# An attention and expert-gather kernel: VectorE's selection of the next tile in sixteen pieces, and twelve gather slots for nine

## What was changed

The number of gather buffers goes from nine to twelve, and the scratch that the program sets aside for DMA descriptors becomes 4,096 bytes. The selection becomes eight pieces `top` (one head each), four pieces `best` (the best pairs of two heads) and four pieces `fi` (the expert numbers of two heads), placed after steps 50 to 63; GpSimd waits for one `fi` piece per 16 gathers. The four matmul pieces `sim` and ScalarE's `P1` move to other steps. The small tiles of the selection are halved.

```diff
-NG = 9
+NG = 12
...
-    nc = bass.Bass("TRN2", target_bir_lowering=False)
+    nc = bass.Bass("TRN2", target_bir_lowering=False, dynamic_dma_scratch_size=4096)
...
-    pair = sb("pair", [128, 4 * 64], F32)
-    fs = sb("fs", [128, 32], F32)
...
-    hot = sb("hot", [128, 256], F32)
...
+    pair = sb("pair", [128, 2 * 64], F32)
+    fs = sb("fs", [128, 16], F32)
...
+    hot = sb("hot", [128, 128], F32)
...
     PE_AT = {2: ["xT"], 4: ["K0"], 5: ["K1"], 6: ["Q0"], 7: ["Q1"], 8: ["V0"], 9: ["V1"],
              10: ["qE"], 12: ["sh0"], 13: ["sh1"], 15: ["bi0"], 16: ["bi1"],
              38: ["aoT"], 40: ["out0"], 41: ["out1"], 44: ["xnT"],
-             46: ["P0"], 47: ["P1"], 48: ["P2"], 49: ["P3"],
-             50: ["sim0"], 51: ["sim1"], 52: ["sim2"], 53: ["sim3"]}
+             46: ["P0"], 47: ["P1"], 48: ["P2"], 49: ["sim0"], 50: ["P3"],
+             52: ["sim1"], 54: ["sim2"], 57: ["sim3"]}
     ACT_AT = {0: ["rs0"], 3: ["xT"], 6: ["K"], 8: ["Q"], 11: ["qE"], 14: ["sh"], 17: ["bi"],
-              39: ["aoT"], 42: ["rs1"], 45: ["xnT"], 48: ["P0"], 50: ["P1"]}
+              39: ["aoT"], 42: ["rs1"], 45: ["xnT"], 48: ["P0"], 51: ["P1"]}
     DVE_AT = {0: ["ln"], 1: ["xln"], 10: ["V"], 17: ["bi"], 29: ["av0"], 37: ["av1"], 42: ["h1"], 43: ["xn"],
-              51: ["top0"], 52: ["top1"], 53: ["fi0", "top2"], 54: ["top3"], 55: ["fi1"]}
+              50: ["top0"], 51: ["top1"], 52: ["best0"], 53: ["fi0"], 54: ["top2"], 55: ["top3"],
+             56: ["best1", "top4"], 57: ["fi1"], 58: ["top5"], 59: ["best2"], 60: ["fi2"],
+             61: ["top6"], 62: ["top7"], 63: ["best3", "fi3"]}
...
-                leave(top_ok.at((t, i)), "BA"[i % 2])
+                leave(top_ok.at((t, 2 * i + 1)), "BA"[i % 2])
...
                 q, g = (t, k // GS - 1) if k >= GS else (t - 1, 64 // GS - 1)
-                if k % GS == 0 and q >= 0:
+                if k % GS == 0 and q >= 0 and not (t == NQT and k >= GS):
...
-            elif what in ("top0", "top1", "top2", "top3"):
-                i = int(what[3])
-                src = [psB, psA][i % 2]
-                w.wait_ge(*sim_ok.at((t, i)))
-                for z in range(4):
-                    o = 4 * i + z
-                    m = e.max(out=val[:, 8 * o:8 * o + 8], in_=src[:, 256 * z:256 * (z + 1)])
+            elif what[0:3] == "top":
+                h = int(what[3])
+                src = [psB, psA][h // 2 % 2]
+                w.wait_ge(*sim_ok.at((t, h // 2)))
+                for side in range(2):
+                    o, c0 = 2 * h + side, 512 * (h % 2) + 256 * side
+                    m = e.max(out=val[:, 8 * o:8 * o + 8], in_=src[:, c0:c0 + 256])
                 done(m)
-                for z in range(4):
-                    o = 4 * i + z
+                for side in range(2):
+                    o, c0 = 2 * h + side, 512 * (h % 2) + 256 * side
                     m = e.max_index(out=idx[:, 8 * o:8 * o + 8], in_max=val[:, 8 * o:8 * o + 8],
-                                    in_values=src[:, 256 * z:256 * (z + 1)])
-                m.then_inc(*top_ok.up((t, i)))
+                                    in_values=src[:, c0:c0 + 256])
+                m.then_inc(*top_ok.up((t, h)))
                 w.wait_ge(*top_ok.now())
-            elif what in ("fi0", "fi1"):
-                i = int(what[2])
-                q = t - 2
-                o0 = 64 * i
-                v4 = val[:, o0:o0 + 64].rearrange("p (h s a) -> p h s a", s=2, a=8)
-                f4 = idf[:, o0:o0 + 64].rearrange("p (h s a) -> p h s a", s=2, a=8)
-                e.tensor_copy(idf[:, o0:o0 + 64], idx[:, o0:o0 + 64])
+            elif what[0:4] == "best":
+                i = int(what[4])
+                v4 = val[:, 32 * i:32 * i + 32].rearrange("p (h s a) -> p h s a", s=2, a=8)
+                e.tensor_copy(idf[:, 32 * i:32 * i + 32], idx[:, 32 * i:32 * i + 32])
                 done(e.tensor_tensor(
                     out=pair.rearrange("p (h a b) -> p h a b", a=8, b=8),
-                    in0=v4[:, :, 0, :].unsqueeze(3).to_broadcast([128, 4, 8, 8]),
-                    in1=v4[:, :, 1, :].unsqueeze(2).to_broadcast([128, 4, 8, 8]), op=AO.add))
-                for h in range(4):
+                    in0=v4[:, :, 0, :].unsqueeze(3).to_broadcast([128, 2, 8, 8]),
+                    in1=v4[:, :, 1, :].unsqueeze(2).to_broadcast([128, 2, 8, 8]), op=AO.add))
+                for h in range(2):
                     m = e.max(out=fs[:, 8 * h:8 * h + 8], in_=pair[:, 64 * h:64 * (h + 1)])
                 done(m)
-                for h in range(4):
+                for h in range(2):
                     m = e.max_index(out=pk[:, 8 * h:8 * h + 8], in_max=fs[:, 8 * h:8 * h + 8],
                                     in_values=pair[:, 64 * h:64 * (h + 1)])
                 done(m)
+            elif what[0:2] == "fi":
+                i = int(what[2])
+                q = t - 2
+                wo0 = 64 * (q % 2) + 16 * i
+                f4 = idf[:, 32 * i:32 * i + 32].rearrange("p (h s a) -> p h s a", s=2, a=8)
...
-                wo0 = 64 * (q % 2) + 32 * i
-                done(e.tensor_scalar(out=wall[:, wo0:wo0 + 32], in0=fs[:, :], scalar1=0.0,
+                done(e.tensor_scalar(out=wall[:, wo0:wo0 + 16], in0=fs[:, :], scalar1=0.0,
...
@@ -725,7 +728,7 @@
             for s in range(64):
                 n = 64 * q + s
                 b = n % NG
-                w.wait_ge(*fi_ok.at((q, s // 32)))
+                w.wait_ge(*fi_ok.at((q, s // 16)))
                 if n >= NG:
                     w.wait_ge(*up_ok.at(divmod(n - NG, 64)))
```

More of the change, by code:

```diff
@@ L121, in build_core_program @@
     idf = sb("idf", [128, 16 * 8], F32)
-    pair = sb("pair", [128, 4 * 64], F32)
-    fs = sb("fs", [128, 32], F32)
-    pk = sb("pk", [128, 32], U32)
-    pa = sb("pa", [128, 32], U32)
-    pb = sb("pb", [128, 32], U32)
-    hot = sb("hot", [128, 256], F32)
-    hob = sb("hob", [128, 256], F32)
-    seli = sb("seli", [128, 64], F32)
+    pair = sb("pair", [128, 2 * 64], F32)
+    fs = sb("fs", [128, 16], F32)
+    pk = sb("pk", [128, 16], U32)
+    pa = sb("pa", [128, 16], U32)
+    pb = sb("pb", [128, 16], U32)
+    hot = sb("hot", [128, 128], F32)
+    hob = sb("hob", [128, 128], F32)
+    seli = sb("seli", [128, 32], F32)
     fi = sb("fi", [128, 2 * 64], I32)
@@ L691, in vector @@
                                 op0=AO.bitwise_and)
-                wo0 = 64 * (q % 2) + 32 * i
-                done(e.tensor_scalar(out=wall[:, wo0:wo0 + 32], in0=fs[:, :], scalar1=0.0,
+                done(e.tensor_scalar(out=wall[:, wo0:wo0 + 16], in0=fs[:, :], scalar1=0.0,
                                      scalar2=None, op0=AO.max))
-                eight = iota8[:, :].unsqueeze(1).to_broadcast([128, 32, 8])
+                eight = iota8[:, :].unsqueeze(1).to_broadcast([128, 16, 8])
                 for hot_, at_ in ((hot, pa), (hob, pb)):
                     m = e.tensor_tensor(out=hot_.rearrange("p (c a) -> p c a", a=8),
-                                        in0=at_[:, :].unsqueeze(2).to_broadcast([128, 32, 8]),
+                                        in0=at_[:, :].unsqueeze(2).to_broadcast([128, 16, 8]),
                                         in1=eight, op=AO.is_equal)
@@ L703, in vector @@
                     m = e.tensor_tensor(out=h4, in0=h4,
-                                        in1=f4[:, :, z, :].unsqueeze(2).to_broadcast([128, 4, 8, 8]),
+                                        in1=f4[:, :, z, :].unsqueeze(2).to_broadcast([128, 2, 8, 8]),
                                         op=AO.mult)
@@ L707, in vector @@
                 for z, hot_ in ((0, hot), (1, hob)):
-                    m = e.reduce_sum(out=seli[:, 32 * z:32 * (z + 1)],
+                    m = e.reduce_sum(out=seli[:, 16 * z:16 * (z + 1)],
                                      in_=hot_.rearrange("p (c a) -> p c a", a=8), axis=AX.X)
                 done(m)
-                e.scalar_tensor_tensor(out=fi[:, wo0:wo0 + 32], in0=seli[:, 0:32], scalar=256.0,
-                                       in1=seli[:, 32:64], op0=AO.mult,
+                e.scalar_tensor_tensor(out=fi[:, wo0:wo0 + 16], in0=seli[:, 0:16], scalar=256.0,
+                                       in1=seli[:, 16:32], op0=AO.mult,
                                        op1=AO.add).then_inc(*fi_ok.up((q, i)))
```

## The computation

```python
# x: [4, 4096, 1024] f32, D = 1024
x = x + attn(layernorm(x))     # 16 heads of 64, causal window of 256, relative bias
x = x + peer(layernorm(x))

def peer(x):                   # 8 heads, 256 x 256 = 65,536 experts, 8 of them per head
    xn = rmsnorm(x) * norm_w
    q = (xn @ w_q.T).reshape(b, t, 8, 2, 128)
    sim1 = einsum('bthd,hkd->bthk', q[..., 0, :], keys[:, :, 0, :])   # 256 per head
    sim2 = einsum('bthd,hkd->bthk', q[..., 1, :], keys[:, :, 1, :])
    s1, i1 = top_k(sim1, 8); s2, i2 = top_k(sim2, 8)
    all_sc = (s1[..., :, None] + s2[..., None, :]).reshape(b, t, 8, 64)
    all_idx = (i1[..., :, None] * 256 + i2[..., None, :]).reshape(b, t, 8, 64)
    fs, pk = top_k(all_sc, 8)
    fi = take_along_axis(all_idx, pk, axis=-1)       # 64 experts per token
    hidden = gelu(einsum('btd,bthkd->bthk', xn, expert_down[fi])) * relu(fs)
    return einsum('bthk,bthkd->btd', hidden, expert_up[fi])
```

## Baseline

| | |
|---|---|
| time, median of 3 runs | 3572.71 us (3563.89 to 3587.58) |
| the profiled execution: its time, its span | 3570.59 us, 3568.9 us |
| spans of the 8 cores | 3532.5 to 3568.9 us |
| granted TensorE clock, mean of a core | 0.691 to 0.701 of full speed |
| busy share: PE, DVE, ACT, POOL | 48%, 44%, 52%, 29% |
| moved by DMA (as written) | 573.64 MB, of them 550.57 MB by GpSimd's queue |
| first gather's wait for the first selection | 161.3 us |

### Profiler output for the unedited kernel

The page is one execution under the profiler, slowest core; times in us unless marked ns, Lnnn a source line. Parts: engine busy times, 40 slices in busy tenths (PEclk is TensorE's granted clock), DMA queues, the critical chain, the costliest instruction groups (busy, mean ns, idle before and its releaser), DMA issues.

```text
span 3568.9 us, 38997 instructions; the slowest of 8 cores (3532.5 to 3568.9 us)
## 1 busy us (share of the span) xinstructions
PE 1718.4 (48%) x12144; PEld 954.6 (27%) x12144; DVE 1569.3 (44%) x3519; ACT 1845.4 (52%) x3372; POOL 1024.7 (29%) x1041
## 2 busy tenths in 40 slices
PE   4555444644535355454545535354454545545323
PEld 3332222322323133222322323232222323322100
DVE  1344445353454535445353453535445353444523
ACT  1265464644736455464645646455474745646433
POOL 0023232323323233232323323232322332323332
PEclk9676675767667677676867767677766767767655
DMA  9199998999999999898999999899998989999999
GB/s 182 27 167 168 153 169 144 172 159 164 169 154 170 150 174 170 156 168 153 171 154 173 169 159 168 149 176 174 154 169 158 169 151 176 174 152 169 160 170 167
DMA packets 157453, 573.64 MB, mean 161 GB/s; under 512 B 17856, under 2 KB 19904, under 8 KB 155584
## 3 DMA queue, kind: packets, MB, share of 16 engines
q0 software_dynamic: 149328, 550.57, 93.8%
q1 hardware_dynamic: 7920, 20.59, 1.8%
HBM read 1113.20 MB, written 8.39 MB: 314 GB/s over the span
## 4 chain that ended last, share of the span: by engine, by line
DMA 47%; DVE 17%; PE 14%; issue 12%; ACT 6%; POOL 3%; DVEq 1%; another core or an unknown queue 0%; ACTq 0%; POOLq 0%; SPq 0%
DMA gb<-expd,fi 46%; PE psU L287 7%; POOL gb L731 3%; DVE idx L666 3%; DVE gb L575 3%; ACT gb L479 3%; DVE val L662 2%; PE psA L261 2%; PE psA L435 2%; DVE diag L589 2%; PE psA L343 1%; DVE pk L685 1%; DMA relf<-reld 1%; DVE seli L708 1%; ACT L491 1%
## 5 line engine op out<-in xcount | busy, mean ns | idle before, releaser
L479 ACT ACTIVATE gb<-gb 128x1024 bf16<-128x1024 bf16 x1024 | 1079.5, 1054 | 1411.9 <-DVE gb L575 1393.0
L731 POOL DMA_INDIRECT gb<-expd,fi x1024 | 1017.4, 994 | 2521.1 <-PE psU L287 2145.4
L575 DVE TENSOR_TENSOR gb<-gb,xn 128x1024 bf16<-128x1024 bf16 x1024 | 705.4, 692 | 1613.5 <-DMA gb<-expd,fi 1592.8
L287 PE MATMUL psU<-gb,diag 128*128 128x512 bf16 x2048 | 720.1, 515 | 797.5 <-DVE diag L589 796.1
L287 PEld LDWEIGHTS psU<-gb,diag 128*128 128x128 bf16 x2048 | 234.8, 122 | 1205.4 <-issue 1128.1
L406 PE MATMUL psT<-ident,att 128*128 128x128 bf16 x768 | 86.5, 268 | 246.8 <-ACT att L470 170.3
L589 DVE TENSOR_TENSOR diag<-ident,hw 128x512 bf16<-128x512 bf16 x256 | 177.6, 694 | 42.8 <-DVE hw L580 39.3
L479 ACT ACTIVATION_READ_ACCUMULATOR gb<-gb 128x1 f32 x1024 | 192.1, 188 | 0.0
L261 PE MATMUL psA<-xT,wk 128*128 128x128 bf16 x1152 | 99.6, 266 | 108.1 <-ACT xT L470 108.1
L406 PEld LDWEIGHTS psT<-ident,att 128*128 128x128 bf16 x768 | 64.6, 121 | 288.2 <-issue 287.4
L343 PE MATMUL psA<-qe,picks 128*128 128x448 bf16 (+1 forms) x256 | 85.9, 466 | 111.2 <-ACT qe L470 111.2
(11 more groups left out here) (103 smaller groups left out, 2371.5 us busy)
## 6 DMA issues: line engine op xcount, KB each, us to landing
gb<-expd,fi POOLq DMA_INDIRECT x1024
xr<-xh SPq DMA_DIRECT2D x18, 512.0 KB, 10.4
out<-xr SPq DMA_DIRECT2D x16, 512.0 KB, 9.3
wp<-wpd POOLq DMA_DIRECT2D x4, 1024.0 KB, 77.8
wk<-wkd POOLq DMA_DIRECT2D x2, 1024.0 KB, 16.0
wv<-wvd POOLq DMA_DIRECT2D x2, 1024.0 KB, 29.7
wq<-wqd POOLq DMA_DIRECT2D x2, 1024.0 KB, 43.6
wo<-wod POOLq DMA_DIRECT2D x2, 1024.0 KB, 57.0
```

Of the source, the lines that this page charges most:

```text
L287: m = e.matmul(psU[:, 512 * half:512 * (half + 1)], diag[:, 128 * (s % (2 * GS)):128 * (s % (2 * GS) + 1)], gb[:, 2048 * b + 1024 + 512 * ...
L479: e.activation(out=gd, in_=gd, func=AF.Copy, accum_out=hid[:, k:k + 1]).then_inc(*hid_ok.up((t, k)))
L575: e.tensor_tensor(out=gd, in0=gd, in1=xn[:, D * (t % 2):D * (t % 2 + 1)], op=AO.mult).then_inc(*dot_ok.up((t, k)))
L731: e.indirect_dma_start(out=gb[:, 2048 * b:2048 * (b + 1)], out_offset=None, in_=expd[:, :], in_offset=IndirectOffsetOnAxis(ap=fi[:, 64 * ( ...
```

## A guess before measuring

The prediction took the gathers to bound the kernel, with the DMA queue dry only at tile ends. From 3573 us it took 135 us for fifteen ends and 3 us for the first selection: 3435 us, range 3400 to 3510 us.

## Measured

Run time went down by 3.6%.

| | before | after |
|---|---|---|
| time, median of 4 runs | 3570.11 us (3563.89 to 3587.58) | 3445.54 us (3443.58 to 3446.07) |
| ratio, 95% interval | | 0.9642 (0.9608 to 0.9677) |
| spans of the 8 cores | 3532.5 to 3568.9 us | 3427.4 to 3441.9 us |
| GpSimd's queue, share of 16 DMA engines | 93.8% | 98.4% |
| VectorE busy | 1569.3 us | 1621.5 us |

The change took 124.6 us off. VectorE does 52 us more work than before, and the time fell all the same. The ratios compare fast executions with fast ones, and one slow execution of the kernel with the small scratch alone, at 3698.6 us, is left out of its ratio. The page of the kernel after, slowest core: DMA busy tenths and GB/s by fortieth of the span (parts 2 and 3), the chain that ended last (part 4), and two groups of part 5. Lines 289, 577, 591 and 734 are what lines 287, 575, 589 and 731 were.

A forecast was written before the change was run, and what follows sets the result against it.

The forecast's parts named there:

- What bounds the kernel: Whole kernel: the gathers bound it, DMA share 1.04 at 169 GB/s in mid-tile; only at tile ends does the queue run dry.
- the selection fits between the steps: Tile's end, VectorE: some 25 us of selection spread over 14 steps, 45 us in all, whose own work needs about 13.
- pieces and buffers work together: Tile's end: pieces leave at most a few microseconds of selection between steps; three more buffers, some 3.2 us each, cover that.
- the scratch is harmless: Gather issue on GpSimd: 4 KB of descriptor scratch hold enough gathers, so the forecast adds no time for waits for space.
- The rival: GpSimd waits for descriptor space, exposing 994 ns in one gather of four: 254 us more, about 3690 us; slower by over 1%: 0.06.
- what a tile's end costs: Gather queue at each tile's end: 10.0 us lost, fifteen ends 150 us, of which nine tenths, 135 us, were taken as gain.
- small waits will stay in some tiles: Tiles after the change: one of two reasons for taking 135 us of the 150 us; no size of its own.
- eight cores that never pause may move a little less each: DMA rate of all cores: the other reason for taking 135 us of the 150 us; no size of its own.
- The few microseconds of the first selection: Start of the kernel: the first 16 gathers need only two heads, which takes 3 us off.

## Looking back

### Why the prediction was right, and which term was off

**What bounds the kernel: right.** The prediction took the expert gathers as the limit, with the DMA engines full in mid-tile and idle at each tile's end, where VectorE's burst of selection held back the diagonal matrices, so that no gather buffer came free. After the change the queue of GpSimd's gathers has 98.4% of the 16 DMA engines instead of 93.8%, with the same bytes. The main cause of the gain is that this hole of 10.1 us in the DMA queue at each tile's end is closed. With ten and eleven buffers in place of nine, and of the rest of the change only the small scratch, the hole measured 7.0 and 3.5 us and the kernel took 3519 and 3487 us; with twelve, 0.2 us and 3445 us. GpSimd's longest stop between gathers was 20.8 to 21.3 us in all of these, so the stop alone was not the cost.

**That the selection fits between the steps: right.** The prediction spread 25 us of selection over 14 steps, between which it had room. At a tile's end VectorE is now busy for some 10 of 12 us, and for 52 us more in all, and the DMA share of the same stretches stays at 1.02 to 1.04.

**That pieces and buffers work together: more than was needed.** The prediction let the pieces shorten the gap and "three more buffers [...] hold the queue over that", and did not ask whether each alone would do. Sixteen pieces with nine buffers took 3443.3 us, twelve buffers with the burst 3445.1 us, both together 3445.5 us. With nine buffers and the pieces no more than two of 190 stretches of 12 us fall below a share of 0.98 on any core, one of them just behind the first gathers, so there was nothing much left for the three buffers to hold over.

**That the scratch is harmless: right.** The rival, GpSimd waiting for descriptor space and 3690 us, did not come: the scratch of 4 KB alone gave a ratio of 1.0001 (0.9979 to 1.0023), and with twelve buffers GpSimd's instruction for a gather still takes 1000 ns against 994 ns before.

**The term that was mis-sized: what a tile's end costs.** The prediction counted 10.0 us per end, 150 us in all, and took nine tenths, 135 us, for two reasons: "small waits will stay in some tiles", and "eight cores that never pause may move a little less each". The first did not happen: between 208 and 3400 us no core's DMA share falls below 0.98 in any stretch of 12 us, and each of the eight moves 171 GB/s. The second did, and was larger than the tenth that it shared: 135 us for the ends and 3 us for the first selection were counted, and 124.6 us came. The hole's size was about right, 10.1 us, though by way of one stretch that doesn't belong to it: at 152 GB/s the share was 1.02, so the queue was not dry there, only slower. But its price was lower, since while one core's queue is empty its neighbour moves more. Two stretches of the kernel before, cores 4 and 5:

```profile
core 4: us, PE busy (x) PEld busy (x) DVE busy (x) ACT busy (x) POOL busy (x), PEclk, DMA share, GB/s
1212.00:1224.00 12.00, 3.57 (x8) 1.02 (x8) 8.52 (x30) 6.12 (x14) 2.61 (x3) 0.55 0.30 45
1224.00:1236.00 12.00, 1.89 (x8) 0.71 (x8) 3.00 (x5) 3.83 (x9) 5.76 (x6) 0.74 1.04 200
...
core 5: us, PE busy (x) PEld busy (x) DVE busy (x) ACT busy (x) POOL busy (x), PEclk, DMA share, GB/s
1212.00:1224.00 12.00, 0.00 (x0) 0.00 (x0) 10.75 (x40) 2.35 (x5) 0.00 (x0) 0.53 1.05 198
1224.00:1236.00 12.00, 3.56 (x10) 1.17 (x11) 8.24 (x26) 5.77 (x12) 3.18 (x3) 0.61 0.12 15
```

While core 4 moves 45 GB/s, core 5 moves 198; then core 5 falls to 15 and core 4 moves 200. The DMA share (the last column but one) is 1.05 and 1.04 in the two fast stretches, and 1.04 at 169 GB/s in mid-tile too, so it doesn't tell 170 from 200; only the last column does, and in these stretches too nearly all that moves is gathers. The purest case is the end of the run, where core 4 only writes its last output and core 5 still gathers, with nothing but gathers in its queues:

```profile
core 4: us, PE busy (x) PEld busy (x) DVE busy (x) ACT busy (x) POOL busy (x), PEclk, DMA share, GB/s
...
3524.00:3536.00 12.00, 3.31 (x8) 1.02 (x8) 2.54 (x4) 1.35 (x3) 0.00 (x0) 0.64 0.11 44
...
core 5: us, PE busy (x) PEld busy (x) DVE busy (x) ACT busy (x) POOL busy (x), PEclk, DMA share, GB/s
...
3524.00:3536.00 12.00, 4.72 (x11) 1.20 (x9) 4.23 (x7) 5.62 (x11) 5.14 (x6) 0.50 1.06 213
```

A core alone gathers at 213 GB/s, one whose partner gathers too at 170. The partner's hole of 10.1 us thus gives back 10.1 x (213 - 170) / 170 = 2.6 us, and an end costs 7.5 us net: 15 x 7.5 = 113 us. This is an estimate from the traces, and no run took the partner's share away, but three measurements bear it out. The mean of the eight cores' spans fell from 3549.6 to 3435.0 us in the profiled executions, by 114.6 us. With ten, eleven and twelve buffers and the burst kept, the mean of the cores fell by 36, 36 and 33 us, 106 us in all, for 9.9 us of hole closed at each of 15 ends: 7.0 us per end, and not 9.9. And in stretches at a share of 1 or more the cores of the kernel before moved 172.1 to 173.7 GB/s, those of the kernel after 170.8 to 171.6.

The time is that of the slowest core, and in the profiled executions that fell by 127.0 us, more than the mean. The cores of a pair ended 27 to 34 us apart in the kernel before, 6 to 11 us in the kernel after. While one runs alone, the pair moves 213 GB/s where it could move 340, so the 22 us by which the mean gap shrank are worth 22 x 127 / 340 = 8 us: 113 + 8 = 121 us by this estimate, against 124.6 us measured.

This is what the Trainium skill has in "HBM Reference", section "Specifications (TRN2)": the two cores of a pair share one memory's bandwidth, about 358 GB/s each when both stream and about 425 GB/s for one alone. The trace agrees for the core alone (each written byte is two read, so 213 GB/s is 426 read) and lies below for both (170 is 340 read). The same section of the Trainium skill advises to benchmark a change bound by DMA with the pair active. For the prediction's sum this means that the rate in mid-tile is that of a shared memory, and that part of a hole goes to the other core.

**The few microseconds of the first selection: in the trace, not in the time.** The prediction took 3 us off for it. The first gather starts 6.4 us earlier, but the kernel with twelve buffers and the old selection, whose first gather waits 161.5 us, took the same 3445 us. GpSimd's lead is gone by its thirteenth gather: it stops for 23.96 us before it and issues it at 201.9 us, where the kernel with the old selection stops for 12.25 us and issues it at 197.4 us. What became of the few microseconds of transfers done ahead stays open.

### What to carry to other kernels

When transfers are the limit, ask of each long stop of the issuing engine whether the queue ran empty behind it: a stop of 21 us left the queue empty for 10 us with nine buffers and for 0.2 us with twelve. Size the reserve as transfers queued against the longest gap between releases (a gather landed 14 us after its issue in the median with nine buffers and 24 us with twelve and the pieces, against the stop of 21 us), measure the hole, and close it either by depth or by breaking the burst that causes it; here a second cure bought nothing, and the pieces alone did with 12 KB less of buffers in each partition. And price a hole with the other core in mind: look at the partner's GB/s in the same stretch before multiplying the idle time by the number of tiles.

### What the runs showed of the hardware

- The DMA share was 1.03 at 170 GB/s and 1.06 at 213 GB/s: it showed whether the queues were empty, not how fast they moved.
- In the kernel before, the cores of each pair (0 and 1, 2 and 3, 4 and 5, 6 and 7) drifted apart until their holes alternated (those of cores 0 and 1 begin at about 364 and 358 us at the first tile's end, at 3334 and 3304 us at the last), and ended 27 to 34 us apart (3559.7 and 3532.5, 3535.7 and 3564.0, 3535.2 and 3568.9, 3566.3 and 3534.3 us). After the change, without holes, no pair is over 11 us apart.
- The mean of the cores fell by 36, 36 and 33 us with the tenth, eleventh and twelfth buffer, and the time by nothing more when the burst was broken up as well: what is left is the gathers at some 171 GB/s per core.
